# Levels of odd heads on the other diagonal of the array, grams in turn, and an earlier load of frames

**Trace summary.** The page is one execution under the profiler, slowest core; times in us unless marked ns, Lnnn a source line. Parts: engine busy times, 40 slices in busy tenths (PEclk is TensorE's granted clock), DMA queues, the critical chain, the costliest instruction groups (busy, mean ns, idle before and its releaser), DMA issues. The chain is left out here.

```text
span 7482.3 us, 270118 instructions
## 1 busy us (share of the span) xinstructions
PE 5941.5 (79%) x110960; PEld 5243.8 (70%) x110960; DVE 4379.5 (59%) x8175; ACT 4588.5 (61%) x12584; POOL 4137.8 (55%) x1564
## 2 busy tenths in 40 slices
PE   8898878777688787788777788776578777778999
PEld 6787767666577676677666676666477666668888
DVE  3222267677577776677676676765556666663222
ACT  4444466666576666666666566665677676675444
POOL 0000058888478887488788388886255555551000
PEclk9999989899899988899898898987789888889999
DMA  2222322222322322322221322222200111000000
GB/s 42 50 42 50 86 65 52 59 68 71 99 51 45 98 70 40 105 51 67 68 66 36 113 51 67 59 69 61 95 25 20 39 44 44 10 20 17 20 17 11
DMA packets 778799, 404.41 MB, mean 54 GB/s; under 512 B 687242, under 2 KB 728468, under 8 KB 772116
## 3 DMA queue, kind: packets, MB, share of 16 engines
q1 hardware_dynamic: 777620, 387.35, 21.6%
HBM read 188.07 MB, written 178.19 MB: 49 GB/s over the span
## 5 line engine op out<-in xcount | busy, mean ns | idle before, releaser
L317 DVE TENSOR_REDUCE sums<-prod 128x64 f32<-128x4288 f32 (+31 forms) x640 | 1951.0, 3048 | 891.7 <-issue 614.5
L290 POOL TENSOR_TENSOR prod<-KU,expo 128x3840 f32<-128x3840 f32 x160 | 1154.3, 7214 | 0.0
L290 POOL TENSOR_TENSOR prod<-SA,expo 128x3840 f32<-128x3840 f32 x160 | 1153.2, 7207 | 0.0
L1588 PE MATMUL ffn_dn<-ffn_w,ffn_hid 128*128 128x128 f32 x6400 | 884.1, 297 | 242.9 <-ACT ffn_hid L1632 237.3
L1588 PEld LDWEIGHTS ffn_dn<-ffn_w,ffn_hid 128*128 128x128 f32 x6400 | 862.5, 211 | 290.2 <-ACT ffn_hid L1632 233.3
L1632 ACT ACTIVATE ffn_hid<-ffn_up,ffn_b 128x256 f32<-128x256 f32 x1600 | 661.6, 473 | 589.1 <-PE ffn_up L1577 585.5
L275 POOL TENSOR_TENSOR prod<-KU,expo 128x576 f32<-128x576 f32 (+11 forms) x240 | 708.2, 2965 | 544.5 <-ACT expo L379 544.1
L764 PE MATMUL xps<-X,PQ 64*64 64x64 f32 x20480 | 896.5, 231 | 112.9 <-ACT PQ L1131 83.9
L791 PE MATMUL ring<-PQ 64*64 64x64 f32 x20480 | 901.3, 227 | 96.1 <-ACT kqT L1116 68.1
L764 PEld LDWEIGHTS xps<-X,PQ 64*64 64x64 f32 x20480 | 784.4, 145 | 202.3 <-issue 201.8
L1577 PE MATMUL ffn_up<-ffn_x2T,ffn_w 128*128 128x256 f32 x3200 | 830.9, 404 | 56.5 <-ACT ffn_hid L1632 54.7
(11 more groups left out here) (126 smaller groups left out, 10646.2 us busy)
## 6 DMA issues: line engine op xcount, KB each, us to landing
s_scratch<-level SPq DMA_DIRECT2D x640, 128.0 KB, 2.7
SA<-s_scratch SPq DMA_DIRECT2D x20, 2048.0 KB, 14.4
KU<-s_scratch SPq DMA_DIRECT2D x20, 2048.0 KB, 9.6
rk_scratch<-soft SPq DMA_DIRECT2D x160, 128.0 KB, 2.6
rkrow<-soft SPq DMA_DIRECT2D x80, 256.0 KB, 2.4
u_scratch<-X SPq DMA_DIRECT2D x160, 128.0 KB, 2.7
z_scratch<-zrow SPq DMA_DIRECT2D x160, 128.0 KB, 2.7
h_scratch<-Z SPq DMA_DIRECT2D x80, 256.0 KB, 3.2
```

The source lines that it names most:

```text
L290: pool.tensor_tensor(self.value_columns(g, t, m, D), self.state_of(g, t)[:, m:D, :], self.expo[g][:, m:D].unsqueeze(2).to_broadcast([P, D ...
L317: dve.tensor_reduce(self.sums[g][:, t % 2, :], self.value_columns(g, t, 0, columns(t)).rearrange("p s d -> p d s"), AX_X, ALU.add).then_in ...
L1588: last = pe.matmul(dn[e % 2][:, k * IN:(k + 1) * IN], hid[e % 2][:, f, k * P:(k + 1) * P], w2[:, e, f, :], start=(f == 0), stop=(f == FC - 1))
```

**Old kernel.**

- median of 3 runs: 7489.16 us (7478.4 to 7497.27)
- the profiled execution: 7484.54 us, span 7482.3 us
- busy in the span: PE, DVE, ACT, POOL: 79%, 59%, 61%, 55%
- busy in 100 us of the tile stage (2600 to 2700): PE, DVE, ACT, POOL: 80.03, 74.39, 68.27, 87.47 us
- granted TensorE clock, mean: 0.897

**Reference program.**

```python
frames = xp[:, idx]                          # 64 sequences, 158 frames
h = einsum(frames * w, Wm)                   # MDCT, then a layer norm
q, k, v, rk, rv, beta, rbeta = split(normed @ W_slow.T)   # 8 heads of 64, softmax on q, k, rk
def fw_step(W, inp):                         # delta rule over 64 steps
    v_old = einsum(W, kt)
    W = W + (bt * (vt - v_old)) kt^T
    return W, W qt
def rec_step(carry, inp):                    # again, read with softmax of its own output
    R, h = carry
    qh = softmax(h)
    R = R + (bt * (vt - R kt)) kt^T
    h = zt + R qh
    return (R, h), h
...                                          # output projection, layer norm, MoE of 8 + 2 experts
```

**Modification.** The four levels are made two at a time, into two banks: one holds the even heads of both levels, one the odd heads. An odd head's product of frame 0 goes to the partitions of frame 1 and the other way round, so that even and odd heads use all four quarters of the array in turn. Both banks are given to ScalarE at the end of the pair, and each is stored with four transfers in place of two (per frame and level). The two strict grams of the first system, even heads and odd heads, are issued in turn instead of one after the other. A tile's frames are loaded right after the store of the previous tile's residual, in the middle of the body before the one that loaded them until now.

```diff
@@ -586,10 +586,13 @@
                 for n in range(len(LEVELS)):
                     sp.wait_ge(ring_read, OWN_USES * i + own(LEVEL + n) + 1)
                     sp.sem_inc(held, 1)
+                    odd = n % 2
                     for w in range(2):
-                        sp.dma_start(s_d.rearrange("n (j w) h e d -> n w j e h d", w=2)[n, w, bass.ds(i, 1), :, :, :]
-                                     .rearrange("j e h d -> (j e) h d"), level[n][w * S:(w + 1) * S, :, :])\
-                            .then_inc(s_out, 16)
+                        rows = level[n][CHAINS[(w + odd) % 2], :, :].rearrange("p (m c) d -> p m c d", m=2)
+                        for m in range(2):
+                            dst = s_d.rearrange("n (j w) (c b) e d -> n w b j e c d", w=2, b=2)[
+                                n - odd + m, w, odd, bass.ds(i, 1), :, :, :].rearrange("j e c d -> (j e) c d")
+                            sp.dma_start(dst, rows[:, m, :, :]).then_inc(s_out, 16)
 
             def store_res(j):
                 sp.wait_ge(res_ok, j + 1)
@@ -606,14 +609,15 @@
                 store_rk(0)
                 keep_rk(0)
                 store_res(1)
+                load_frames(2)
 
             def body(i, rest, ln, x, k):
-                if ln is not None:
-                    load_frames(ln)
                 if rest is not None:
                     store_rk(rest)
                 if ln is not None:
                     store_res(ln)
+                    if not (isinstance(ln, int) and ln + 1 >= TILES):
+                        load_frames(ln + 1)
                 sp.wait_ge(x_ok, 12 * i + 12)
                 sp.sem_inc(held, 1)
                 for w in range(2):
@@ -633,7 +637,7 @@
                 for s in (rk_out, u_out, z_out):
                     sp.wait_ge(s, 32 * PT * (x + 1))
                     sp.sem_inc(held, 1)
-                sp.wait_ge(s_out, 32 * len(LEVELS) * PT * (x + 1))
+                sp.wait_ge(s_out, 64 * len(LEVELS) * PT * (x + 1))
                 sp.sem_inc(held, 1)
                 recurrence.load(sp, x)
 
@@ -642,7 +646,7 @@
             sp.wait_ge(rk_out, 32 * TILES)
             sp.wait_ge(u_out, 32 * TILES)
             sp.wait_ge(z_out, 32 * TILES)
-            sp.wait_ge(s_out, 32 * len(LEVELS) * TILES)
+            sp.wait_ge(s_out, 64 * len(LEVELS) * TILES)
             sp.wait_ge(rkrow_in, 16 * TILES)
 
         @block.tensor
@@ -739,8 +743,15 @@
                             pe.wait_ge(res_ok, j + 2)
                         pe.wait_ge(masked_ok, 6 * (j - 1) + 5)
                     src = kqT[:, :, 0, :]
-                    gram(1, src, src, 0)
-                    gram(2, src, src, 1)
+                    pe.sem_inc(held_pe, 1)
+                    for c in range(H // 2):
+                        for odd, slot in ((0, 1), (1, 2)):
+                            rows = slice(odd * D, odd * D + D)
+                            for w in CHAINS:
+                                last = pe.matmul(ab[slot][w, c * S:(c + 1) * S], src[rows, c, w], src[rows, c, w],
+                                                 start=True, stop=True)
+                            if c == H // 2 - 1:
+                                last.then_inc(gram_full, 1)
                 else:
                     if first:
                         pe.wait_ge(values_ok, 2)
@@ -844,15 +855,18 @@
             def make_levels(i):
                 pe.wait_ge(rkrow_in, 16 * (i + 1))
                 pe.wait_ge(x_ok, 12 * i + 12)
-                for n, t in enumerate(LEVELS):
-                    bank = take_ring(i, LEVEL + n)
+                for n in range(0, len(LEVELS), 2):
+                    banks = [take_ring(i, LEVEL + n + odd) for odd in range(2)]
                     pe.sem_inc(held_pe, 1)
-                    for h in range(H):
-                        for w in range(2):
-                            rows = slice(w * S, w * S + t)
-                            last = pe.matmul(bank[CHAINS[w], h * D:(h + 1) * D], rkrow[rows, h * D:(h + 1) * D],
-                                             X[1][rows, h, :], start=True, stop=True)
-                    last.then_inc(ring_full, 1)
+                    for m, t in enumerate(LEVELS[n:n + 2]):
+                        for h in range(H):
+                            odd, column = h % 2, (m * H // 2 + h // 2) * D
+                            for w in range(2):
+                                rows = slice(w * S, w * S + t)
+                                last = pe.matmul(banks[odd][CHAINS[(w + odd) % 2], column:column + D],
+                                                 rkrow[rows, h * D:(h + 1) * D], X[1][rows, h, :], start=True, stop=True)
+                            if m == 1 and h >= H - 2:
+                                last.then_inc(ring_full, 1)
 
             def round_(i, level):
                 for u in range(UNITS):
@@ -1149,7 +1163,7 @@
 
             def copy_level(i, n):
                 if not (isinstance(i, int) and i == 0):
-                    act.wait_ge(s_out, 32 * len(LEVELS) * i)
+                    act.wait_ge(s_out, 64 * len(LEVELS) * i)
                 act.wait_ge(ring_full, OWN_USES * i + own(LEVEL + n) + 1)
                 act.copy(level[n][:].rearrange("p h d -> p (h d)"), ring[(LEVEL + n) % 3][:]).then_inc(ring_read, 1)
 
```

**Effect.** New time over old: 0.9918, so faster.

The changed kernel takes 7429.05 us (median; 7418.79 to 7436.76), the kernel before, beside it on the same chips, 7493.22 us: ratio 0.9918, 95% interval [0.9904, 0.9931], 64 us less. The profiled execution has a span of 7434.6 us (7482.3 before). Busy time hardly moves on VectorE, ScalarE and GpSimd (4386.1, 4586.0 and 4139.5 us; 4379.5, 4588.5 and 4137.8 before); TensorE's falls from 5941.5 to 5843.3 us, and its mean granted clock from 0.897 to 0.885.

What follows compares the result with a forecast made beforehand. In the tile stage no engine was taken as always busy; the late load of frames was where time was expected. From 7489 us, 75 for frames and 20 for levels and grams gave 7394, predicted as 7395, 8 in 10 between 7340 and 7455.

Steps and rivals of the forecast that it cites:

- 75 us for the frames: Tile stage, four group boundaries: loading frames behind the residual's store removes 89 us of waiting, less 15 lost to level stores.
- 20 for the levels and grams: Tile stage: levels in four quarters take little over 2 us instead of 4.09, grams under 2; 0.25 us a tile counted.
- The step that carries the forecast: Boundaries between groups of 16 tiles: frames, queued behind the recurrence's loads, hold up TensorE; issued earlier, they arrive before the boundary.
- the frames ended last at four boundaries of groups: At a boundary TensorE stood still 22.33 us until frames came; VectorE had its own loads 29 us before that.
- one of the longer ones four times, 89 us: TensorE's wait for frames, taken as 22.3 us at each of four boundaries.
- 15 us to be lost to the 16 stores: Boundaries: 16 half-size level stores in place of 8 delay the group loads VectorE waits for; 15 us taken off the gain.
- the 28 us: Boundaries, if a half-size store costs a full issue: group loads come 7 us later, four times.
- The slower side: Quarters don't overlap, tiles pay some 1 us for the copy, VectorE's wait replaces the frames': about 7570 us; slower 0.06.
- GpSimd sets the pace in half of the tiles: Tile stage: GpSimd, near 88% busy, sets the pace in about half the tiles; levels and grams counted at 0.25 us a tile.

**Why the prediction was right, and where its sum was off.**

The forecast was 7395 us, 94 us less, from 75 us for the frames and 20 for the levels and grams; measured were 7429.05 us, 64 us less, inside the range of 7340 to 7455. The step that carries the forecast held: TensorE stood still for 84.2 us at four boundaries between groups of 16 tiles because the frames stood behind the groups' loads, and with the frames issued earlier 55.1 us of that came back there. Of the forecast's two terms the first was too large by some 20 us, and the second did not come at all.

**The frames are the gain: right, and shown.** With their load alone moved from behind a boundary's loads to the middle of the tile before, the kernel took 7418.89 us, ratio 0.9884: more than the whole change gives (0.9918). With all the rest and the frames left late it took 7607.11 us, ratio 1.0133. The prediction said that the frames ended last at four boundaries of groups and that VectorE had had its own loads long before; the traces agree: TensorE's waits of 23.31, 22.33, 16.94 and 21.58 us for frames, 84.2 in all, are gone. The prediction took one of the longer ones four times, 89 us.

**What the wait left behind: mis-sized.** The prediction took 15 us to be lost to the 16 stores, through VectorE's longer wait for the group's loads. That was half of the 28 us that it worked out for the case that an issue of half the heads costs as much as one of all. With the frames alone, and no store added, 69.1 of the 84.2 us came back at the boundaries: a loss of 15 us that the sum did not have. TensorE waited only 2.4 us at the frames' product there, so where most of these 15 went stays open. In the whole change 55.1 came back, and TensorE waited 22.3 us for VectorE. So the 16 stores cost another 14 us here, and 19 and 20 us where they alone were changed. That both losses together, 29 us, are near the 28 is chance. An issue of half the heads does cost as much. The level stores in the two traces (duration in ns, minimum, median, maximum), each followed by those of one boundary (timeline):

```profile
L590 SPq DMA_DIRECT2D s_scratch<-level x640: 595/603/1886, 90.3 to 5215.1; - x160
...
1977.90 8.44 SPq L590 DMA_DIRECT2D s_scratch<-level  x8
...
1991.84 0.36 SPq L241 DMA_DIRECT2D KU<-rk_scratch  x1
```

```profile
L595 SPq DMA_DIRECT2D s_scratch<-level x1280: 595/603/2648, 89.2 to 5162.6; - x183
...
1967.36 15.46 SPq L595 DMA_DIRECT2D s_scratch<-level  x16
...
1986.16 0.36 SPq L241 DMA_DIRECT2D KU<-rk_scratch  x1
```

128 KB each before and 64 KB after, 603 ns to issue both times (medians): sixteen take 15.46 us at this boundary where eight took 8.44. The first of the group's loads, which wait for all of them, is issued 18.8 us after the first store where it was 13.9. With the frames early in both, splitting the stores with the old levels brought VectorE's four waits from 42.4 to 60.9 us and the boundaries' gain from 69.1 to 50.3 us; storing whole banks in the changed kernel brought 59.5 down to 37.6 us and 55.1 up to 75.1 us.

**The levels and grams: wrong.** The prediction counted 0.25 us a tile, 20 us, from products that take half the time. TensorE's busy time for the levels fell from 331.4 to 200.2 us, and for the strict grams of the first system from some 91 to 68.1 us, as hoped. Between the boundaries the tiles were 1.1 us slower all the same, and 12.1 us in a second trace of the changed kernel, where with the frames alone they were 5.3 us faster. One tile, before and after (timeline of TensorE; L853 and L866 are the levels, L801 and L812 the turn behind them, products with the identity that transpose the next tile's first powers):

```profile
2191.15 4.09 PE L853 MATMUL ring<-X,rkrow 32*64 32x64 f32 x128
...
2197.09 1.61 PE L801 MATMUL ring<-masks,PQ 64*64 64x64 f32 x48 [1.85 <-ACT level L1154]
...
2200.25 0.68 PE L801 MATMUL ring<-masks,PQ 64*64 64x64 f32 x16 [1.54 <-ACT PQ L1121]
```

```profile
2167.89 1.32 PE L866 MATMUL ring<-X,rkrow 32*64 32x64 f32 x64
...
2169.97 1.16 PE L866 MATMUL ring<-X,rkrow 48*64 48x64 f32 x64 [0.76 <-ACT level L1168]
...
2173.38 2.82 PE L812 MATMUL ring<-masks,PQ 64*64 64x64 f32 x48 [2.26 <-ACT level L1168]
2176.55 1.12 PE L812 MATMUL ring<-masks,PQ 64*64 64x64 f32 x16 [0.35 <-ACT PQ L1135]
```

From the first level to the end of the next tile's turn it is 9.78 us both times (2200.93 - 2191.15, 2177.67 - 2167.89). The products end sooner, then TensorE waits 0.76 us for ScalarE to empty the first bank, 2.26 instead of 1.85 us for the last one, and the turn's first 48 records take 2.82 us instead of 1.61. The granted clock of the turn (windows: stretch, us, busy us of PE, PEld, DVE, ACT, POOL, PEclk, DMA share, GB/s), before and after:

```profile
2195.00:2202.00 7.00, 3.60 (x77) 2.89 (x73) 4.48 (x5) 5.69 (x21) 4.08 (x2) 1.00 0.69 133
```

```profile
2172.00:2178.00 6.00, 4.27 (x66) 4.02 (x67) 3.60 (x5) 4.46 (x17) 3.78 (x2) 0.55 0.50 103
```

1.00 is the upper level, 2.4 GHz, and 0.55 mostly the lower, 1.2 GHz, after idle times of 0.76 and 2.26 us, where before there was one of 1.85 us. Over the kernel, against the 131 us saved on the levels stand 61.4 us of idle time at the levels (none before), 51 us more before the turn (252.0 to 303.1) and 54 us more of the turn itself (228.4 to 282.8 us busy for the same 5120 records).

The traces of all eight runs, of kernels with and without each part of the change, tell which of these costs time. From a tile's first level to the start of the next turn it is 6.77 to 6.87 us in the mean of 79 tiles in every one of them: the idle time only uses up what the products save. But the turn, from its first product to its last, takes 3.37 to 3.43 us in the four kernels with the old levels, at a mean granted clock of 0.73 to 0.75, and 3.85 to 3.88 us in the four with quarters, at 0.55 to 0.56. The turn was at the upper level throughout in 32 of the 79 tiles before, and in 5 after. That is some 0.45 us a tile, 36 us over the kernel; the tiles between boundaries lose 17 to 29 us with the quarters, read from the starts of the same product in each tile, in kernels timed on the same chip. The lower clock in the turn thus goes with the levels made in pairs in four quarters, and with nothing else that was changed; that it alone makes them cost time was not tried by itself. Nor was it tested that GpSimd sets the pace in half of the tiles, as the prediction had it. The grams in turn were tried: with them and the frames the kernel took 7424.28 us, with the frames alone 7418.89 us.

**The slower side** (about 7570 us if quarters don't overlap, each tile pays 1 us for the copy and the stores eat up the gain) did not come: quarters overlap, 18 ns a record against 32. The wait for the copy did come, 61.4 us over 80 tiles, but it took only what the products had saved. VectorE's wait did take the place of the frames', at 22.3 us in place of 84.2. With the frames left late, the rest of the change did lose, at 7607.11 us; there it was still the frames that came last.

**What to carry to other kernels.**

A load that the next stage can't start without belongs ahead of a burst of loads in the same queue, not behind it; moving that one issue was worth more here than the whole change it came with. The time to issue these stores went by their number and not by their bytes (603 ns for 128 KB and for 64 KB), so a layout that splits a transfer has to be priced at the place where something waits behind it. Making an engine's products faster gives nothing where the next one waits for another engine to empty the bank; look at the time from its start to the end of what follows, not at its busy time.

**What the runs showed that I had not expected.**

- The order of one queue decides whether 16 stores a tile and the quarters cost little or much: with the frames late they cost 1.33%, with the frames early some 0.3% (ratio 0.9918 where the frames alone have 0.9884).
- The issue of a store from 64 partitions has the same median, 603 ns, for four heads and for eight.
- With the levels in four quarters, 18 ns a record against 32 ns in two, TensorE's granted clock was lower: 0.87 from 900 to 5100 us where the kernel before had 0.89, and the frames moved without quarters, with 8 or 16 stores, 0.90. The turn, the products right behind the levels, took 3.85 us where it took 3.37.
